# A segment-sum graph kernel: window bases from one row of destinations, and the test of the windows on the columns

### What does this kernel compute?

```python
dst = dst[argsort(dst)]                                 # 106250 destinations, ascending
sums = segment_sum(edge_attr_96, dst, 6250)             # (6250, 96)
cnt  = segment_sum(ones, dst, 6250)
e_aggr = sums / maximum(cnt, 1.0)
h = concatenate([x, e_aggr, u[0]], axis=1) @ W1 + b1     # (6250, 256)
h = relu((h - mean(h, 0)) * rsqrt(var(h, 0) + 1e-5) * gamma + beta)
out = layernorm(x + h @ W2 + b2)                         # (6250, 128)
```

### Which lines change?

- The bases are no longer minima over all destinations. One operation takes the first destination of each group from one row (partition 0 of the columns), cut to N - 1 and raised to the group's lowest allowed base. TensorE spreads them with one matmul instead of two.
- The test of the windows acts on the differences that the one-hots use: they and the node numbers are centred by 19.5, and the largest absolute values over all groups are compared with 20. The tail of the last group, which holds padding, is left out by two partial reductions.
- The first part of the ring is loaded by ScalarE's queue, ahead of its other work; ScalarE's weight loads wait for that part, where they waited for the destinations.
- The columns are loaded as 4 groups and then all others, both ahead of the ring's later parts. The first block of x is loaded behind the first reload of the ring, and the last x (`xT_end`, `x_last`) ahead of the last step instead of in step 0.
- Four groups are multiplied ahead of the branch instead of two; the warm-up matmuls go from 8 and 4 to 4, 4, 5 and 6.
- All differences are taken ahead of the flag, and the one-hots of groups 4 to 7 behind it, ahead of the branch.
- `acc` is cleared by 13 instructions instead of one.

```diff
-MAKE_FIRST = {-1: [(0, 1)], 0: [(0, 2)], 4: [(0, 3), (0, 4)], 9: [(1, 0), (1, 1)], 13: [(1, 2)]}
+MAKE_FIRST = {3: [(0, 2)], 5: [(0, 3), (0, 4)], 9: [(1, 0), (1, 1)], 13: [(1, 2)]}
-EARLY = 2
+EARLY = 4
+CENTRE = (W - 1) / 2
+LAST_E = E - (NG - 1) * GE
...
         def _(sp):
-            sp.dma_start(D[:, :, :], dst_rows).then_inc(s_dst, 16)
-            sp.dma_start(low[:, :], lowest).then_inc(s_low, 16)
-            soon = GPB + FIRST
-            sp.dma_start(dcols[:, 0:soon, :], dst_cols[:, 0:soon, :]).then_inc(s_dcol, 16)
+            sp.dma_start(row0[:, :, :], dst_cols[0:1, :, :]).then_inc(s_dst, 16)
+            sp.dma_start(low[:, :], lowest.rearrange("(o a) t -> o (a t)", o=1)).then_inc(s_low, 16)
+            sp.dma_start(dcols[:, 0:FIRST, :], dst_cols[:, 0:FIRST, :]).then_inc(s_dcol, 16)
+            sp.dma_start(dcols[:, FIRST:NG, :], dst_cols[:, FIRST:NG, :]).then_inc(s_dcol_rest, 16)
...
-            load_part(0, 0)
-            sp.dma_start(dcols[:, soon:NG, :], dst_cols[:, soon:NG, :]).then_inc(s_dcol_rest, 16)
             for k in range(1, len(PARTS)):
                 load_part(k, 0)
-            sp.dma_start(x_blk[:, :, :], x_g[:, 0, :, :]).then_inc(s_x, 16)
+
+            def load_first_x():
+                sp.dma_start(x_blk[:, :, :], x_g[:, 0, :, :]).then_inc(s_x, 16)
...
                     if x_too and k == 2:
                         load_x(b)
+                    if isinstance(b, int) and b == 0 and k == 0:
+                        load_first_x()
...
                 next_step(0, False, False)
-                load_last_x()
                 with sp.Fori(1, NB - 1) as b:
                     next_step(b, True, False)
+                load_last_x()
                 next_step(NB - 1, True, True)
...
-            pool.memset(acc[:, :], 0.0).then_inc(s_acc0, 1)
+            for at in range(0, ACC_W, NPB):
+                ins = pool.memset(acc[:, at:at + NPB], 0.0)
+            ins.then_inc(s_acc0, 1)
...
         def _(act):
+            a, z = PARTS[0]
+            act.dma_start(ring[:, a:z, :], edge_g[:, a:z, :]).then_inc(s_edge[0], 16)
             act.wait_ge(s_const, 3)
             act.activation(act_spare[:, :], eps[:, :], ACT.Sqrt).then_inc(s_table, 1)
-            act.wait_ge(s_dst, 16)
+            act.wait_ge(s_edge[0], 16)
...
             pe.wait_ge(s_warm, 1)
-            warm_up(8)
+            warm_up(4)
...
-            for t in range(2):
-                ins = pe.matmul(ps_nm[:, BASES_AT + t:BASES_AT + NG:2], base[:, t:t + 1].broadcast_to([PAIRS, P]),
-                                ident[0:PAIRS, 0:PAIRS], start=True, stop=True)
-            ins.then_inc(s_rows, 1)
+            pe.matmul(ps_nm[:, BASES_AT:BASES_AT + NG], ones[0:1, 0:1].broadcast_to([1, P]), base[:, :],
+                      start=True, stop=True).then_inc(s_rows, 1)
             warm_up(4)
-
-            pe.wait_ge(s_bad, 1)
-            pe.matmul(ps_h[1][0:1, 0:2], ones[0:PAIRS, :], bad[:, 2, :], start=True, stop=True).then_inc(s_nbad, 1)
...
             for j in range(EARLY):
                 group(0, j)
+            warm_up(5)
+            pe.wait_ge(s_bad, 1)
+            pe.matmul(ps_h[1][0:1, 0:3], ones[:, :], bad[:, :], start=True, stop=True).then_inc(s_nbad, 1)
+            warm_up(6)
             fl = on_flag(pe)
...
             dve.wait_ge(s_dst, 16)
-            dve.tensor_reduce(base[:, :], D[:, :, :].bitcast(mybir.dt.uint32), AX.X, ALU.min).then_inc(s_base, 1)
-            dve.tensor_reduce(most[:, :], D[:, :, :], AX.X, ALU.max).then_inc(s_most, 1)
+            dve.wait_ge(s_low, 16)
+            dve.scalar_tensor_tensor(base[:, :], row0[:, :, 0], float(N - 1), low[:, :], ALU.min,
+                                     ALU.max).then_inc(s_base, 1)
...
+                bases_of = ps_nm[:, BASES_AT + a:BASES_AT + z].unsqueeze(2).broadcast_to([P, z - a, SLOTS])
+                dve.scalar_tensor_tensor(dloc[:, a:z, :], dcols[:, a:z, :], CENTRE, bases_of, ALU.subtract,
+                                         ALU.subtract).then_inc(s_dloc, 1)
...
             one_hot(0, 0)
             one_hot(0, 1)
...
             one_hot(0, 2)
             one_hot(0, 3)
-            local_dst(FIRST, GPB + FIRST)
+            dve.wait_ge(s_dcol_rest, 16)
+            local_dst(FIRST, NG)
...
+            whole, part = LAST_E // SLOTS, LAST_E % SLOTS
+            dve.tensor_reduce(far[:, 0:1], dloc[:, 0:NG - 1, :], AX.XY, ALU.max,
+                              apply_absolute_value=True).then_inc(s_far, 1)
+            dve.tensor_reduce(far[0:whole, 1:2], dloc[0:whole, NG - 1, :], AX.X, ALU.max,
+                              apply_absolute_value=True).then_inc(s_far, 1)
+            dve.tensor_reduce(far[0:whole + 1, 2:3], dloc[0:whole + 1, NG - 1, 0:part], AX.X, ALU.max,
+                              apply_absolute_value=True).then_inc(s_far, 1)
+            dve.wait_ge(s_far, 3)
+            dve.tensor_scalar(bad[:, :], far[:, :], W / 2, None, ALU.is_ge).then_inc(s_bad, 1)
...
+            dve.tensor_scalar(flag[0:1, 0:1], x_mean[0:1, 0:1], 0.5, None, ALU.is_ge).then_inc(s_flag, 1)
+            one_hots(0, 1)
...
             def step(b, dense, at):
-                if not dense:
-                    one_hots(b, MAKE_FIRST[-1][0][1])
...
-                    if not dense and j == 2:
-
-                        dve.wait_ge(s_dcol_rest, 16)
-                        local_dst(GPB + FIRST, NG)
```

More of the change, by code:

```diff
@@ L55 @@
 assert MARGIN <= AT_VISIT < AT_STATISTICS[0] < AT_STATISTICS[1]
+assert LAST_E % SLOTS and 0 < LAST_E < (P - 1) * SLOTS
 assert NG == 2 * PAIRS and 0 < REST <= min(PARTS[0][1], FIRST, BATCHES[0][1]) and ACC_W >= N + W
@@ L144, in gnn_kernel @@
         stats = sb("stats", [P, 2, NB + 1, 6])
-        D = sb("D", [PAIRS, 2, GE], i32)
+        row0 = sb("row0", [1, NG, SLOTS], i32)
         dcols = sb("dcols", [P, NG, SLOTS], i32)
         dloc = sb("dloc", [P, NG, SLOTS])
[L148 to L152, removed]
+        base = sb("base", [1, NG])
+        far = sb("far", [P, 3])
+        low = sb("low", [1, NG])
+        bad = sb("bad", [P, 3])
         base_row = sb("base_row", [1, NB + 1, 20], i32)
@@ L214, in gnn_kernel @@
         s_brow = sem("s_brow")
-        s_most = sem("s_most")
+        s_far0 = sem("s_far0")
+        s_far = sem("s_far")
         s_bad = sem("s_bad")
@@ L675, in step @@
                     if not dense and j == BANKS.index(4):
-                        pe.wait_ge(s_dloc, 3)
+                        pe.wait_ge(s_dloc, 2)
                     group(b, j)
@@ L803, in _ @@
             dve.wait_ge(s_iota, 1)
-            dve.tensor_copy(low_nodes, iota[:, 0:W]).then_inc(s_nodes, 1)
+            dve.tensor_scalar(low_nodes, iota[:, 0:W], CENTRE, None, ALU.subtract).then_inc(s_nodes, 1)
+            dve.memset(far[:, :], 0.0).then_inc(s_far0, 1)
             dve.wait_ge(s_dst, 16)
-            dve.tensor_reduce(base[:, :], D[:, :, :].bitcast(mybir.dt.uint32), AX.X, ALU.min).then_inc(s_base, 1)
-            dve.tensor_reduce(most[:, :], D[:, :, :], AX.X, ALU.max).then_inc(s_most, 1)
+            dve.wait_ge(s_low, 16)
+            dve.scalar_tensor_tensor(base[:, :], row0[:, :, 0], float(N - 1), low[:, :], ALU.min,
+                                     ALU.max).then_inc(s_base, 1)
             def local_dst(a, z):
-                dve.tensor_tensor(dloc[:, a:z, :], dcols[:, a:z, :],
-                                  ps_nm[:, BASES_AT + a:BASES_AT + z].unsqueeze(2).broadcast_to([P, z - a, SLOTS]),
-                                  ALU.subtract).then_inc(s_dloc, 1)
+                bases_of = ps_nm[:, BASES_AT + a:BASES_AT + z].unsqueeze(2).broadcast_to([P, z - a, SLOTS])
+                dve.scalar_tensor_tensor(dloc[:, a:z, :], dcols[:, a:z, :], CENTRE, bases_of, ALU.subtract,
+                                         ALU.subtract).then_inc(s_dloc, 1)
             def one_hot(b, j):
@@ L830, in one_hots @@
                 dve.tensor_tensor(dest, nodes, where, ALU.is_equal).then_inc(s_oh, z - a)
[L834 to L841, removed]
             dve.wait_ge(s_rows, 1)
@@ L844, in _ @@
             local_dst(0, FIRST)
-            dve.wait_ge(s_most, 2)
-            dve.tensor_tensor(bad[:, 2, :], bad[:, 0, :], bad[:, 1, :], ALU.add).then_inc(s_bad, 1)
+            dve.wait_ge(s_nodes, 1)
             dve.wait_ge(s_dloc, 1)
-            dve.wait_ge(s_nodes, 1)
             one_hot(0, 0)
             one_hot(0, 1)
[L852 to L861, removed]
             one_hot(0, 2)
             one_hot(0, 3)
-            local_dst(FIRST, GPB + FIRST)
+            dve.wait_ge(s_dcol_rest, 16)
+            local_dst(FIRST, NG)
@@ new lines, in _ @@
+            dve.wait_ge(s_far0, 1)
+            dve.wait_ge(s_dloc, 2)
+            whole, part = LAST_E // SLOTS, LAST_E % SLOTS
[5 more added lines that the diff above has]
+                              apply_absolute_value=True).then_inc(s_far, 1)
@@ new lines, in _ @@
+            dve.wait_ge(s_far, 3)
```

(17 more changed lines are left out.)

### Where does the old version spend its time?

One profiled execution on the slowest core, in us unless ns is written; L12 is line 12 of the kernel. 1 busy time (PEld: TensorE's weight loads), 2 busy tenths in 40 slices (PEclk: granted clock), 3 DMA queues, 4 the chain that ended last, 5 costly groups with the idle time before them and its releaser, 6 DMA issues.

```text
span 199.3 us, 9852 instructions
## 1 busy us (share of the span) xinstructions
PE 175.8 (88%) x3723; PEld 135.5 (68%) x3723; DVE 145.3 (73%) x494; ACT 95.6 (48%) x251; POOL 72.1 (36%) x63
## 2 busy tenths in 40 slices
PE   7665994669999999999999999999999998999940
PEld 2354993655959587786959596776958446998830
DVE  2969459457887888878788878788775564776781
ACT  2000053072471737354462727364454347999961
POOL 8700004415144260807153351708063500344650
PEclk9999669999999999999999999999999999999995
DMA  5999989975998979898998979897952000033333
GB/s 121 331 343 376 342 253 312 363 263 163 312 382 275 379 230 390 268 394 297 325 362 289 377 265 367 285 394 268 353 171 58 3 0 0 31 128 120 143 130 99
DMA packets 32693, 49.64 MB, mean 249 GB/s; under 512 B 1598, under 2 KB 29368, under 8 KB 32672
## 3 DMA queue, kind: packets, MB, share of 16 engines
q1 hardware_dynamic: 31782, 48.84, 71.6%
q10 hardware_dynamic: 890, 0.55, 1.0%
HBM read 46.18 MB, written 3.20 MB: 248 GB/s over the span
## 4 chain that ended last, share of the span: by engine, by line
PE 72%; issue 7%; DMA 7%; DVE 6%; ACT 4%; SPq 1%; ACTq 1%; DVEq 0%
PE seg L609 40%; PE ps_h L638 10%; PE ps_h L643 9%; DMA ring<-in_edge 7%; PE seg L697 6%; PE ps_h L660 3%; ACT ring L541 2%; DVE onehot L830 1%; ACT ring L549 1%; DVE stats L935 1%; DVE cntT L922 1%; DVE y L1088 1%; PE ps_h L631 0%; PE seg L643 0%; PE seg L723 0%
## 5 line engine op out<-in xcount | busy, mean ns | idle before, releaser
L609 PEld LDWEIGHTS seg<-onehot,ring 128*48 128x48 f32 (+1 forms) x3328 | 83.6, 127 | 23.8 <-issue 19.8
L609 PE MATMUL seg<-onehot,ring 128*48 128x52 f32 (+1 forms) x3328 | 89.2, 214 | 11.7 <-issue 6.5
L953 DVE TENSOR_TENSOR acc<-acc,seg 113x40 f32 x208 | 40.2, 193 | 29.4 <-PE seg L609 21.1
L484 ACT ACTIVATE cnt_rows<-acc 17x512 f32 (+1 forms) x44 | 27.6, 627 | 55.9 <-DVE acc L953 55.5
L411 POOL TENSOR_TENSOR x_mid<-x_blk,x_mean 128x512 f32<-128x512 f32 x12 | 12.5, 1045 | 90.7 <-ACT x_junk L470 90.7
L830 DVE TENSOR_TENSOR onehot<-ps_ft,dloc 128x640 f32<-128x640 f32 (+1 forms) x60 | 41.0, 715 | 1.5 <-issue 1.5
L697 PE MATMUL seg<-w2c,ring 128*128 128x128 f32 (+1 forms) x196 | 24.6, 280 | 2.4 <-ACT ring L541 1.8
L697 PEld LDWEIGHTS seg<-w2c,ring 128*128 128x128 f32 (+1 forms) x196 | 22.7, 191 | 4.7 <-issue 2.7
L423 POOL TENSOR_TENSOR meanT<-acc,inv_rows 113x512 f32<-113x512 f32 x11 | 23.4, 2125 | 3.7 <-ACT hT L477 2.1
L477 ACT ACTIVATE hT<-ps_h,hb 128x512 f32 (+1 forms) x23 | 15.8, 688 | 16.2 <-PE ps_h L643 16.2
L638 PE MATMUL ps_h<-xT,w1x 128*128 128x512 f32 x44 | 21.7, 616 | 0.0
(11 more groups left out here) (108 smaller groups left out, 115.9 us busy)
## 6 DMA issues: line engine op xcount, KB each, us to landing
ring<-in_edge SPq DMA_DIRECT2D x37, 776.0 KB, 5.8
ring<-in_edge SPq DMA_DIRECT2D x12, 970.0 KB, 6.4
x_blk<-in_x SPq DMA_DIRECT2D x12, 256.0 KB, 4.1
out<-xc SPq DMA_DIRECT2D x11, 256.0 KB, 2.0
D<-in_dst_rows SPq DMA_DIRECT2D x1, 416.0 KB
dcols<-in_dst_cols SPq DMA_DIRECT2D x1, 374.0 KB, 8.2
xT_end<-in_xt SPq DMA_DIRECT2D x1, 309.0 KB
out<-xc SPq DMA_DIRECT2D x2, 128.0 KB, 2.9
```

The source lines that it names most:

```text
L484: ins = act.activation(cnt_rows[k:k + TC + 1, :], acc[CNT - TC:FP, ds(d * NPB, NPB)], ACT.Identity)
L609: ins = pe.matmul(seg[BANKS[j]][at:at + z - a, 0:WM], ring_s[j][s][:, a:z], streamed, start=s == 0, stop=s == SLOTS - 1)
L953: ins = dve.tensor_tensor(window, window, seg[BANKS[j]][0:FP, 0:W], ALU.add)
```

### How fast was the old version?

| | |
|---|---|
| time, median of 3 runs | 200.18 us (198.55 to 200.23) |
| the profiled execution | 201.41 us, span 199.3 us |
| busy in the span | PE 175.8, DVE 145.3, ACT 95.6, POOL 72.1 us |
| mean granted TensorE clock | 0.973 of full speed |
| DMA over the span | 49.64 MB, mean 249 GB/s |
| share of the chain that ended last | PE 72%, issue 7%, DMA 7%, DVE 6%, ACT 4% |
| destinations by rows (`D`) | one load, 416.0 KB |
| destinations by columns (`dcols`) | two loads, 42.0 and 374.0 KB; 3.9 and 8.2 us to landing |

### Did it help?

Run time went down by 0.67%.

| | before | after |
|---|---|---|
| median of 20 runs | 200.39 us | 198.78 us |
| ratio, 95% interval | | 0.9933 (0.9904 to 0.9962) |
| profiled execution: time, span | 201.41, 199.3 us | 197.55, 195.7 us |

The kernel became 0.67% faster, about 1.3 us (0.0067 x 200.39). The ratio compares only runs within 1.5% of the fastest of each kernel, so it differs from that of the medians, which lie 1.61 us apart. The forecast was 197.8 us with a range of 195.6 to 200.5.

What follows compares the result with a forecast made beforehand. The first 20 us were taken as bound by loading, with TensorE behind it at a lower clock. Ring data 1.3 us earlier plus 1.1 us from the clock made 2.4 us, 200.18 to 197.8 us, range 195.6 to 200.5.

Steps and rivals of the forecast that it cites:

- the larger term of the sum: At the start, ring data were to come 1.3 us earlier; the sum's other term was 1.1 us.
- Ring data 1.3 us earlier: In the first 20 us: removing the 416 KB load and issuing the first part earlier brings ring data 1.3 us sooner.
- Flag at 10 to 11 us: Ahead of the branch: the slower test puts the flag at 10 to 11 us, where it was written at 9.84.
- The branch comes no earlier: At VectorE's branch: with the flag at 10 to 11 us, no gain in when the branch comes.
- Four groups instead of two, 0.9 us that overlap with the rest: Ahead of the branch: two more groups multiplied by then, about 0.9 us, overlapping with the ring's gain.
- The lower clock, 1.1 us: Denser work from 12 to 20 us shortens TensorE's lower-clock stretch: eleven groups, a tenth less each, about 1.1 us.
- What is gained at the start arrives at the end: From 40 us on TensorE is the limit, so the start's gain should mostly arrive at the end.
- The loads of x moved later are not waited for: Loads of x, moved later by the change: nothing waits for them; no size given.

### Why was the prediction right, and where its steps missed?

It forecast 197.8 us, 2.4 us less than before; the measured change is 0.67%, 1.3 us. The direction and the range held. The size was a little over half, the gain stayed under the 1% that was held most likely (0.54, against 0.36 for within 1%), and the larger term of the sum was there for another reason than the one given. That the total still lay in the range is in part luck.

**Main cause of the outcome.** The time of the kernel's start is set by a chain: the small loads, the bases, their spreading, the differences, the test, the flag, VectorE's branch, and from there VectorE's list of one-hots and adds. The change shortens both ends of that chain and lengthens its middle. The bases start at 3.88 us instead of 5.10, because no 416 KB stand ahead of the small loads: with those bytes put back in front, bases came at 6.80 us, the flag at 14.44 instead of 11.22, and the kernel took 1.5% more (0.3 to 2.8%) than before the change instead of 0.7% less. The middle, from the bases to the flag, takes 7.3 us instead of 4.7, which gives back 2.6 us and puts the flag 1.4 us later than before. Those 2.6 us are as much as VectorE's idle time there: 1.98 us until the columns of the first four groups are there, and 0.77 us until TensorE's matmul of the test is done. Behind the flag the change wins again: the first add follows after 1.87 us instead of 3.06, and the 12th add comes 6.7 us after the first instead of 7.4. So the first add comes 0.2 us later than before the change and the 12th 0.5 us earlier; the 20th comes 0.85 us earlier. That the order around the branch (one-hots of groups 4 to 7 and a subtraction of 0.92 us moved ahead of it) made these distances shorter is read from the two traces; no kernel moved it alone. How the lead grows from there to the measured 1.3 us is not shown, since TensorE's stops and its lower clock, between 17 and 45 us, differ from one execution to the next by more than that.

**Ring data 1.3 us earlier: the step that failed.** The prediction took the bytes ahead of the ring as the limit, since the chain that ended last before went through a ring load up to 16.97 us. TensorE's waits for the ring were 0.37 us ahead of its first group and 0.66 us for that load, and in the changed kernel it had none. With the same 416 KB loaded again behind the columns, ahead of three parts of the ring, no group waited for its features, the first 19 adds took the same 10.2 us and the ratio was 0.9955 (0.9915 to 0.9995) against 0.9933; with them in front of the small loads it was 1.0151. It was the order of the bytes that mattered, not their number. The 1.3 us were also not worked out: 1.1 to 1.2 us of transfer and an issue 1 us earlier were named, and not how they combine. TensorE's first groups did start earlier, at 7.32 us instead of 9.82, where 6 to 7 was forecast.

**Flag at 10 to 11 us: a little too early.** It came at 11.22 us, and in other executions of nearly the same code at 11.69 to 12.92 us. The prediction counted the work of the test but not VectorE's idle time ahead of the flag. Part of that is caused by the five warm-up matmuls that TensorE must finish ahead of the test's small matmul: VectorE's wait for that matmul was 0.77 us in the changed kernel and up to 2.57 us elsewhere. With the five taken out the flag came at 10.15 us and the kernel took 1.35% less than before the change (0.8 to 1.9%), some 1.4 us less than the changed kernel, though the intervals of the two overlap a little. This is a gain that was left lying and no part of the shortfall: the forecast did not count on an earlier flag.

**The branch comes no earlier: right.** First add at 13.09 us against 12.90.

**Four groups instead of two, 0.9 us that overlap with the rest: right that they add nothing of their own up to the 16th add.** With two groups ahead, the 15th add stood 8.04 us behind the first, against 8.05. The 17th to 19th came 0.8 to 1.4 us later in relation to the first, at a granted clock of 0.68 from 20 to 25 us instead of 1.00; whether the two groups caused that is open.

**The lower clock, 1.1 us: the direction showed, the size was too large where it can be read.** The term was a tenth of a microsecond less for each of eleven groups of 16 matmuls, which took 0.57 us each before (176 matmuls in 6.24 us). In the changed kernel the matmuls of that stretch, 186 in 6.12 us, took 0.53 us a group, so 0.04 us less, or about 0.45 us for eleven. The clock was granted at 0.62 and 0.70 in the two stretches from 20 to 30 us before, and after only in the second, at 0.66. No kernel changed the clock alone.

**What is gained at the start arrives at the end: right from 45 us on, not before.** From the groups of step 2 that follow its first hidden layer to the end it takes 151.5 to 152.1 us in all eight kernels. Between 23 and 45 us, though, an earlier start can lose its lead: without the test 2.15 us at the first add were 1.09 in step 2, and without the five warm-ups, in an execution of 200.88 us, a lead of 1.1 us over the changed kernel at the 19th add was a lag of 3.4 us in step 2.

**The loads of x moved later are not waited for, and no price for them earlier: not refuted.** With both put back the ratio was 0.9955 (0.9909 to 1.0001). ScalarE's one wait for x at the start was 2.1 us both before and after the change.

### What carries over to other kernels?

Put small loads that a serial prologue hangs on ahead of large ones on their queue, and ask of each removed load what stood behind it, not only how many bytes it had. On an engine that works in order, put filler such as warm-up matmuls behind the small operation that others wait for, not between its operand and it. A test made on richer data can use operands that are needed anyway, but where all engines branch on its flag every delay of the flag is passed on: in the six kernels with the new order and a test, the first add came 1.87 to 1.88 us behind the flag. Before comparing two traces at one event, see whether a stop like TensorE's here lies ahead of it in one and behind it in the other.

### What did the runs show of the hardware?

TensorE stood still inside groups of 16 matmuls, where nothing is waited for. Here the matmuls between two such stops in the kernel without the test, on TensorE's timeline:

```profile
20.12 1.67 PE L614 MATMUL seg<-onehot,ring 128*48 128x52 f32 x62
23.57 3.13 PE L614 MATMUL seg<-onehot,ring 128*49 128x52 f32 x124 [1.79 <-issue]
27.45 1.49 PE L614 MATMUL seg<-onehot,ring 128*49 128x52 f32 x54 [0.76 <-issue]
```

And the sum of such idle time from 17 to 45 us in the list of waits (engine, line, what ended it, then us in all, times, longest), before and then after:

```profile
PE seg L609 <- issue: 6.2, 4, 1.9
```

```profile
PE seg L614 <- issue: 2.2, 2, 2.0
```

A stop came after 124 matmuls, each with its weight load, so after 248 instructions and the few that wait. From 45 us on, by then in the loop over the steps, there was none in any of the eight kernels. The Trainium skill, "Advanced Engine Details and Errata", section "ISA Cache", gives a line of the sequencer's instruction cache as 256 instructions, and the distance here agrees with it. That the stops are code loading which competes with the ring's loads fits this, but no kernel tested it. Their sums differ by 4.0 us between the two profiled executions, more than the change itself is worth. This is not all a loss, because TensorE's waits for VectorE's adds in the same stretch were 1.8 us before and 3.8 after. It may be why the single pair of profiles overstated the gain.
